# One of three on-chip transfers per sequence moved from SyncE's queue to ScalarE's

### Which function is being tuned?

```python
x = layernorm(x + attention_A(x))                  # rotary, bias, no mask
y = x + attention_B(layernorm(x, ln1_w))           # causal
y = y + moe(layernorm(y, ln2_w))                   # top 2 of 8, gelu
return layernorm(x + y)
# in both attentions, per head of 8 columns, for 256 queries and 256 keys:
#   softmax(q @ k.T / sqrt(8)) @ v
```

### Which lines change?

A step `send` is added to the list, ahead of the first `max` of each sequence of A and B. In it ScalarE waits for what the third transfer reads and overwrites, and issues that transfer on its own queue. SyncE's `pack` issues the first two only. The order of all other steps is as it was.

```diff
 ORDER = """
 ...
-... | A exp 0 4 | W load 4 | A max 1 7 | A xpb 2 | W busy 6 | A pack 2 | A qk 3 1 | A exp 0 5 | A max 2 0 | A pv 0 0
+... | A exp 0 4 | W load 4 | A max 1 7 | A xpb 2 | W busy 6 | A pack 2 | A qk 3 1 | A exp 0 5 | A send 2 | A max 2 0 | A pv 0 0
 ...
-... | A exp 1 4 | A v 3 | A mt 2 0 | A max 3 0 | A ot 0
+... | A exp 1 4 | A v 3 | A mt 2 0 | A send 3 | A max 3 0 | A ot 0
 ...
-... | A pv 3 1 | B mt 0 0 | W load 9 | A exp 3 5 | B max 1 0
+... | A pv 3 1 | B mt 0 0 | W load 9 | A exp 3 5 | B send 1 | B max 1 0
 ...
 """
 ...
+        def part_move(u, part):
+
+            halves = (slice(0, 4, 2), slice(1, 3), slice(0, 4, 3))[part]
+            flat = qs[u][:, :, :, :].rearrange("p w a n -> p (w a) n")
+            return qk[u][part:P:LANES, :, :, :].rearrange("p q w n -> p (q w) n"), flat[:, halves, :]
 ...
-                    flat = qs[u][:, :, :, :].rearrange("p w a n -> p (w a) n")
-                    for part, halves in enumerate((slice(0, 4, 2), slice(1, 3), slice(0, 4, 3))):
+                    for part in range(2):
                         if part == 1:
 ...
-                        sp.dma_start(qk[u][part:P:LANES, :, :, :].rearrange("p q w n -> p (q w) n"), flat[:, halves, :]).then_inc(packed[s][u], 16)
+                        sp.dma_start(*part_move(u, part)).then_inc(packed[s][u], 16)
 ...
+                if step == "send":
+                    act.wait_ge(scaled[u], 2)
+                    if s == "A":
+                        for w in range(2):
+                            act.wait_ge(parted[w], u + 1)
+                    else:
+                        act.wait_ge(a_free, a_done("A", "exp", u, CHUNKS - 1))
+                        act.wait_ge(d_free, d_done("B", "qk", u))
+                    act.dma_start(*part_move(u, PARTS - 1)).then_inc(packed[s][u], 16)
```

More of the change, by code:

```diff
@@ L46 @@
 W vals 1 | W wide 0 | W busy 1 | A split 1 | A xpb 0 | A qk 0 0 | A in 1 | A qk 0 1 | A in 2 | A qk 1 0 | A qk 1 1
[L47 to L80, removed]
+A v 0 | W split 2 | A in 3 | W bias 0 | A send 0 | A max 0 0 | A max 0 1 | A max 0 2 | A v 1 | A max 0 3 | A max 0 4
@@ new lines @@
+A max 0 5 | A max 0 6 | A max 0 7 | A xpb 1 | A send 1 | A max 1 0 | A qk 2 0 | A qk 2 1 | W load 2 | W busy 2
+A mt 0 0 | A max 1 1 | W busy 3 | A mt 0 1 | W vals 2 | A max 1 2 | A max 1 3 | W busy 4 | W load 3 | W busy 5
+A exp 0 0 | A max 1 4 | A exp 0 1 | A max 1 5 | A v 2 | A exp 0 2 | A max 1 6 | A qk 3 0 | A exp 0 3 | A exp 0 4
+W load 4 | A max 1 7 | A xpb 2 | W busy 6 | A pack 2 | A qk 3 1 | A exp 0 5 | A send 2 | A max 2 0 | A pv 0 0
+A mt 1 0 | A exp 0 6 | A max 2 1 | A max 2 2 | A pv 0 1 | A exp 0 7 | A max 2 3 | A pv 0 2 | A max 2 4 | A pack 3
@@ new lines @@
+A exp 1 0 | A max 2 5 | A pv 0 3 | A exp 1 1 | A max 2 6 | W load 5 | W load 6 | A exp 1 2 | A split 2 | A exp 1 3
+A max 2 7 | A ut 0 | A exp 1 4 | A v 3 | A mt 2 0 | A send 3 | A max 3 0 | A ot 0 | A exp 1 5 | A max 3 1 | A pv 1 0
+A max 3 2 | A exp 1 6 | A max 3 3 | A pv 1 1 | A split 3 | A exp 1 7 | W vals 3 | A exp 2 0 | A proj 0 | W load 7
+A max 3 4 | A exp 2 1 | A pv 1 2 | A exp 2 2 | A pv 1 3 | A exp 2 3 | A exp 2 4 | A z 0 | A max 3 5 | A ut 1 | B in 0
+A exp 2 5 | A max 3 6 | A max 3 7 | B pack 0 | A ot 1 | B qk 0 | A proj 1 | A pv 2 0 | A z 1 | A exp 2 6 | A exp 2 7
@@ new lines @@
+A pv 2 1 | A pv 2 2 | A mt 3 0 | A pv 2 3 | B send 0 | B max 0 0 | B pack 1 | B v 0 | B max 0 1 | B max 0 2 | B in 1
+A exp 3 0 | B max 0 3 | W load 8 | A ut 2 | A exp 3 1 | B max 0 4 | B qk 1 | A exp 3 2 | B max 0 5 | A pv 3 0
+A exp 3 3 | B max 0 6 | A ot 2 | B max 0 7 | A exp 3 4 | A pv 3 1 | B mt 0 0 | W load 9 | A exp 3 5 | B send 1
+B max 1 0 | A xpb 3 | B max 1 1 | A exp 3 6 | B max 1 2 | B max 1 3 | B exp 0 0 | A proj 2 | A exp 3 7 | B pack 2
+A pv 3 2 | B exp 0 1 | B max 1 4 | B max 1 5 | A pv 3 3 | B exp 0 2 | B exp 0 3 | A z 2 | B max 1 6 | B in 2
@@ new lines @@
+B pv 0 0 | B exp 0 4 | B exp 0 5 | B max 1 7 | B qk 2 | B pv 0 1 | B mt 1 0 | B exp 0 6 | B exp 0 7 | A ut 3
+W busy 7 | B v 1 | B v 2 | A ot 3 | B pv 0 2 | B pv 0 3 | B exp 1 0 | B exp 1 1 | B send 2 | B max 2 0 | B exp 1 2
+B max 2 1 | B exp 1 3 | B max 2 2 | B exp 1 4 | B exp 1 5 | B pack 3 | A proj 3 | B pv 1 0 | B max 2 3 | B exp 1 6
+B ut 0 | W busy 8 | W busy 9 | A z 3 | B exp 1 7 | B max 2 4 | B in 3 | B pv 1 1 | B max 2 5 | B qk 3 | B max 2 6
+B max 2 7 | W split 3 | W busy 10 | B pv 1 2 | B pv 1 3 | B mt 2 0 | B ut 1 | W split 4 | B ot 0 | B send 3
@@ new lines @@
+B max 3 0 | B v 3 | B exp 2 0 | B max 3 1 | B ot 1 | B exp 2 1 | B max 3 2 | B exp 2 2 | B max 3 3 | B exp 2 3
+B exp 2 4 | B max 3 4 | B exp 2 5 | B max 3 5 | B max 3 6 | B mt 3 0 | B pv 2 0 | B max 3 7 | B exp 2 6 | B exp 2 7
+B proj 0 | B pv 2 1 | B mt 3 1 | B exp 3 0 | B exp 3 1 | B pv 2 2 | B pv 2 3 | B exp 3 2 | B exp 3 3 | B z 0 | B ut 2
+B exp 3 4 | B proj 1 | B exp 3 5 | M in 0 | B pv 3 0 | B exp 3 6 | B exp 3 7 | B pv 3 1 | M logits 0 | M up 0 0
+M up 0 1 | M rank 0 | M route 0 | M tanh 0 | B z 1 | M up 0 2 | B pv 3 2 | M turn 0 | B pv 3 3 | M gate 0 0
@@ new lines @@
+M gate 0 1 | M in 1 | W busy 11 | M cut 0 0 | M gate 0 2 | B ut 3 | M cut 0 1 | M cut 0 2 | M up 0 3 | B ot 2
+M up 1 0 | M logits 1 | M tanh 1 | M gate 0 3 | M rank 1 | M route 1 | M down 0 0 | M up 1 1 | M down 0 1 | B proj 2
+M down 0 2 | M turn 1 | B ot 3 | M cut 1 0 | M gate 1 0 | B z 2 | M gate 1 1 | M cut 1 1 | M down 0 3 | B proj 3
+M in 2 | M up 1 2 | M up 1 3 | M gate 1 2 | M gate 1 3 | M down 1 0 | M rank 2 | M route 2 | M logits 2 | M cut 1 2
+M up 2 0 | M down 1 1 | M tanh 2 | B z 3 | M up 2 1 | M down 1 2 | M turn 2 | M in 3 | M gate 2 0 | M gate 2 1
@@ L81 @@
+M cut 2 0 | M cut 2 1 | M down 1 3 | M proj 0 | M up 2 2 | M up 2 3 | M logits 3 | M gate 2 2 | M cut 2 2 | M gate 2 3
+M up 3 0 | M up 3 1 | M down 2 0 | M down 2 1 | M rank 3 | M tanh 3 | M route 3 | M proj 1 | M down 2 2 | M turn 3
+M gate 3 0 | M gate 3 1 | M gate 3 2 | M end 0 | M cut 3 0 | M end 1 | M cut 3 1 | M down 2 3 | M up 3 2 | M up 3 3
+M down 3 0 | M gate 3 3 | M proj 2 | M down 3 1 | M down 3 2 | M down 3 3 | M end 2 | M proj 3 | M end 3
 """
```

### What does the profiler show before the change?

The page is one execution under the profiler, slowest core; times in us unless marked ns, Lnnn a source line. Parts: engine busy times, 40 slices in busy tenths (PEclk is TensorE's granted clock), DMA queues, the critical chain, the costliest instruction groups (busy, mean ns, idle before and its releaser), DMA issues.

```text
span 191.7 us, 4646 instructions; the slowest of 8 cores (187.5 to 191.7 us)
## 1 busy us (share of the span) xinstructions
PE 170.0 (89%) x1857; PEld 107.5 (56%) x1857; DVE 152.7 (80%) x291; ACT 113.5 (59%) x182; POOL 92.0 (48%) x119
## 2 busy tenths in 40 slices
PE   8764699798998699999999989999999999998980
PEld 5551355443444354445646544566887887886860
DVE  7699999799989477797388999764868897986753
ACT  3230016668796535968784896998745755855400
POOL 6069526280050600037479278891571970953611
PEclk9997579999999957999999999999999999999998
DMA  5632305216200200520200200000000000000020
GB/s 128 153 99 56 110 1 134 65 56 140 57 5 0 87 0 0 142 55 3 84 3 0 89 2 4 1 3 0 3 0 0 5 0 3 0 0 2 18 68 27
DMA packets 12080, 7.69 MB, mean 40 GB/s; under 512 B 1929, under 2 KB 11914, under 8 KB 12058
## 3 DMA queue, kind: packets, MB, share of 16 engines
q1 hardware_dynamic: 11770, 7.06, 13.6%
q10 hardware_dynamic: 288, 0.33, 0.8%
HBM read 3.65 MB, written 0.52 MB: 22 GB/s over the span
## 4 chain that ended last, share of the span: by engine, by line
PE 51%; DVE 27%; ACT 10%; issue 7%; DMA 3%; POOLq 0%; POOL 0%; ACTq 0%; DVEq 0%
PE psum L582 13%; DVE mx L865 12%; PE psum L702 10%; PE psum L686 5%; ACT pt L543 5%; PE psum L660 5%; PE psum L656 4%; DMA pt<-in_w_a 3%; DVE hid L921 3%; PE psum L726 2%; DVE rot L847 2%; PE psum L711 2%; PE psum L773 2%; PE psum L587 2%; PE psum L755 2%
## 5 line engine op out<-in xcount | busy, mean ns | idle before, releaser
L543 ACT ACTIVATE pt<-psum 128x1024 f32<-128x1024 f32 (+1 forms) x64 | 55.8, 917 | 12.7 <-PE psum L686 12.6
L865 DVE TENSOR_REDUCE mx<-psum 128x4 bf16<-128x1024 f32 x32 | 37.1, 1218 | 2.3 <-PE psum L656 2.2
L868 DVE TENSOR_REDUCE mx<-psum 128x6 bf16<-128x768 f32 x32 | 29.4, 954 | 8.8 <-PE psum L660 8.6
L656 PE MATMUL psum<-qk 31*128 31x256 f16 (+1 forms) x256 | 23.3, 277 | 8.8 <-DVE mx L865 2.4
L484 POOL TENSOR_TENSOR cuts<-hid,cuts 128x1024 f16<-128x1024 f32 x11 | 23.3, 2134 | 16.0 <-ACT cuts L568 16.0
L463 POOL TENSOR_SCALAR_AFFINE_SELECT pt<-pt 128x512 f32<-128x512 f32 x32 | 20.2, 642 | 21.7 <-ACT pt L543 21.1
L702 PE MATMUL psum<-pt,v 128*32 128x256 f32 (+1 forms) x512 | 30.1, 358 | 0.1
L469 POOL TENSOR_TENSOR rstd<-ve,halfc 128x2 f32<-128x2 f32 (+1 forms) x12 | 9.8, 816 | 34.4 <-DVE ve L888 20.0
L921 DVE TENSOR_TENSOR hid<-hid,psum 128x1024 f32<-128x1024 f32 x16 | 19.0, 1216 | 6.0 <-ACT hid L559 3.8
L582 PE MATMUL psum<-xs,w1s 128*128 128x256 f16 x192 | 22.6, 273 | 0.0
L686 PE MATMUL psum<-qk 32*128 32x256 f16 (+1 forms) x256 | 19.6, 263 | 1.2 <-DVE mx L865 0.7
(11 more groups left out here) (115 smaller groups left out, 261.8 us busy)
## 6 DMA issues: line engine op xcount, KB each, us to landing
qk<-qs SPq DMA_DIRECT2D x24, 128.0 KB, 2.2
hid<-in_w SPq DMA_DIRECT2D x8, 128.0 KB, 2.7
w2s<-in_w SPq DMA_DIRECT2D x8, 128.0 KB, 2.8
xin<-in_x SPq DMA_DIRECT2D x4, 128.0 KB, 5.0
out<-z SPq DMA_DIRECT2D x4, 128.0 KB, 1.8
ropes<-in_rope SPq DMA_DIRECT2D x1, 256.0 KB, 4.6
pt<-in_w_a ACTq DMA_DIRECT2D x1, 192.0 KB, 5.8
pt<-in_w_b SPq DMA_DIRECT2D x1, 192.0 KB, 3.5
```

What stands on the lines that cost most here:

```text
L543: act.activation(pt[pt_at[at] % PT_SLOTS][:, :, 0:n], src, ACT.Exp, scale=SCALE).then_inc(a_free, 1)
L656: last = pe.matmul(ps[:, to:to + keys], qk[u][g:g + DATA, q, 0, qt * P:(qt + 1) * P], qk[u][g:g + DATA, q, 1, 0:keys], start=s == "A" or q ...
L865: dve.tensor_reduce(mx[u][:, 1:3, heads], ps[:, :].rearrange("p (h t n) -> p t h n", t=TILES, h=2), AX.X, ALU.max).then_inc(d_free, 1)
L868: dve.tensor_reduce(mx[u][:, :, heads], blocks, AX.X, ALU.max).then_inc(d_free, 1)
```

### What were the times without the change?

| what | before |
|---|---|
| time, median of 3 runs | 193.26 us (192.21 to 193.53) |
| time of the profiled execution | 193.37 us |
| span of its slowest core (core 2) | 191.7 us (cores 187.5 to 191.7) |
| TensorE busy | 170.0 us, 89% |
| VectorE busy | 152.7 us, 80% |
| ScalarE busy | 113.5 us, 59% |
| GpSimd busy | 92.0 us, 48% |
| transfers qk from qs | 24 issues, all on SyncE |
| the chain that ended last | TensorE 51%, VectorE 27%, ScalarE 10%, issue 7%, DMA 3% |

### What did the forecast say?

It took TensorE's wait for the late third transfer as the cost: 9 us in three sequences plus 6 us in three more, less about 4, gives plus 11 us. Predicted 204.3 us, range 198.5 to 209.

### Faster or slower?

Run time went up by 13.2%.

| what | before | after |
|---|---|---|
| time, median | 193.28 us | 217.82 us (217.44 to 221.21) |
| ratio, with 95% interval | 1 | 1.132 (1.120 to 1.144) |
| time of the profiled execution | 193.37 us | 221.21 us |
| span of its slowest core | 191.7 us | 219.5 us |
| TensorE busy | 170.0 us | 185.2 us |

The time lies outside the predicted range, on the side that was forecast. Some executions of a kernel are slower than the rest: the ratio is estimated from the fast ones alone, so it is not the quotient of the two medians, and the profiled execution of the changed kernel was a slow one, 3.4 us above the median.

The account below looks back on a forecast made before the run.

Parts of the forecast that it names:

- the side that was forecast: Whole kernel: slower by over 1%, given a chance of 0.93.
- That the transfer would land after TensorE wants it, and in which sequences: Score products: third transfer late in A's third and fourth and B's last five sequences, by 2 to 3.6 us; first two free.
- The sum of the waits: TensorE's waits for the moved transfer: 9 us read off plus 6 us estimated, 15 us in all.
- the deduction: About 4 us taken back from the 15 us of TensorE's waits, leaving plus 11 us.
- the three sequences it could read: A's third and fourth and B's second sequence: TensorE waits of 2.1, 3.3 and 3.6 us.
- two grounds for the deduction: ScalarE may issue up to 1 us early each time; part of a stall falls on waits TensorE had; together about 4 us.
- a stall was priced as waiting only: TensorE's stalls before the maxima: counted by length, 15 us, most of it reaching the end.
- The rival named: Transfers queue on SyncE; a second queue lands the last 0.6 us sooner, giving 192.5 us; faster by over 1%: 0.03.
- the whole forecast: Whole kernel: plus 11 us from late transfers, after the 4 us taken back.

### Why was the prediction wrong in size?

The main cause: the moved transfer starts only when ScalarE comes to it, and TensorE, which needs it at once, stands still 2.4 to 4.1 us in each of six sequences. Those idle stretches cost twice. As waiting they cost about 13.5 us, and about 11 through the granted clock behind them, the share of TensorE's full 2.4 GHz that the chip allows it at a time. That is shown by two runs. With products of constants in five of the waits, and the transfers issued as late as ever, the kernel took 206.89 us instead of 217.82. With the transfers issued by ScalarE too, but as soon as their data were ready, it took 193.43 us, against 192.46 us of the kernel before. The 217.82 us were measured apart from the others, when the kernel before took 193.28 us, so the split is good to about 1 us.

- **That the transfer would land after TensorE wants it, and in which sequences: right.** Ahead of the first two sequences TensorE waited 1.1 and 0.9 us, and before the change 1.4 and 0.8. At the other six it waited 2.4 us or more.
- **The sum of the waits: nearly right before the deduction, too low after it.** The prediction added 15 us (2.1, 3.3 and 3.6 us for the three sequences it could read, 2 us for each of the others) and took 4 back. On the slowest core the six waits were 16.2 us, and 2.8 us of standing at these places had been there before. That leaves 13.4 us: 1.3, 2.5 and 4.1 for the three, and 5.6 for the others. The run with filled waits and the one with early transfers give the same, 206.89 - 193.43 = 13.5 us. So of the two grounds for the deduction both hold, but they were worth less than 4 us. ScalarE did issue the transfer up to 1 us early (once 0.09 us after the exponential ahead of it had begun), and 2.8 us fell on waits that were there; against that, one transfer took 3.9 us on this core and not 2.2. In a run with one late transfer alone, all of the 6.5 us that its stretch lost were in the time of the kernel: nothing was made up later.
- **The step that failed: a stall was priced as waiting only.** The sum had no term for what TensorE does after it has stood still. Around two of the waits the granted clock had a mean of 0.67, where it was 1.00 in the same work before, and TensorE's busy time for the same 1857 products rose from 170.0 to 185.2 us on the slowest core, in an execution that took 3.4 us more than the median. The missing term measured 217.82 - 206.89 = 10.9 us, as much as the whole forecast. The kernel before had the hint: its granted clock was below 0.8 in five of the 40 slices of its span, and one stretch, with an idle 1.5 us at the change from A to B, had a mean of 0.77.
- **The rival named, a gain because a second queue brings the last transfer in sooner: did not show.** With the eight transfers issued early on ScalarE's queue the ratio to the kernel before was 1.004 (0.998 to 1.009). Their median from issue to landing was 2.9 us there, and 2.2 us with all on SyncE. The eight issues of 0.6 us on ScalarE's queue cost nothing that could be measured either.

The Trainium skill, page "DMA: Bandwidth & Descriptors", section "Rules for kernel authors", says to issue a transfer early, compute, and wait for its semaphore late, since the fixed setup cost then overlaps. The runs agree: the same transfers on the same queue took 193.43 us issued early and 217.82 us issued late. The same page of the Trainium skill, section "Issuing engines are not separate DMA queues", says that issuing from several engines only saves the sequencer's time for the issue. The run with the early transfers on ScalarE's queue agrees, at 1.004 times the kernel before.

### What carries over to other kernels?

In this kernel the queue on which the transfer was issued mattered less than its place in the issuing engine's order (193.43 us early and 217.82 us late, on the same queue). Put a transfer where its data become ready, not directly ahead of its consumer, and not behind an engine that lags the consumer. Price a stall of TensorE twice, as its length and as the slower products behind it; here one stall of 3.3 us in a busy stretch cost 6.5 us. If a wait can't be removed, try filling it with products of constants: here that got the second part back, 10.9 us.

### What did the runs show that was not expected?

- **The clock fell with idle stretches of 2.5 us.** Stretches that hold an idle 2.46 or 4.06 us had a mean of 0.67; with idle 0.46 us behind products of constants it stayed at 1.00. The Trainium skill, page "TensorE: Matmul & The Clock Gate", section "What's actually happening", says that the throttled state is the default and activity releases it; the trace agrees, as products of constants kept the clock up.
- **A stretch can have paid already.** At the change from A to B, TensorE stood idle for 1.51 us before the change and 2.42 us after it, and still the same 138 products took 14.64 us instead of 15.00. The granted clock was low there before the change too, 0.77, and had a mean of 0.88 after it. Why it was higher after the longer wait was not tested. Before, then after:

```profile
66.95 0.34 PE L656 MATMUL psum<-qk 31*128 31x256 f16 x4 [1.51 <-issue]
...
64.40:79.40 15.00, 13.47 (x138) 6.54 (x139) 10.07 (x15) 7.68 (x14) 2.85 (x4) 0.77 0.15 42
```

```profile
76.51 0.34 PE L671 MATMUL psum<-qk 31*128 31x256 f16 x4 [2.42 <-issue]
...
73.00:87.64 14.64, 12.18 (x138) 6.11 (x139) 9.91 (x15) 7.68 (x14) 2.89 (x4) 0.88 0.16 42
```

- **ScalarE's queue runs ahead of its engine.** At A's fourth sequence the transfer was issued at 51.67 us, while the copies ahead of it in ScalarE's order started at 51.96 and 52.27:

```profile
51.67 0.60 ACTq L567 DMA_DIRECT2D qk<-qs  x1
51.96 0.47 ACT L538 ACTIVATE v<-psum 128x128 f32<-128x128 f32 x2
52.27 0.36 ACT L542 ACTIVATE mt<-psum 16x256 f16<-16x256 f32 x1
```

- **SyncE's order has a price too.** With the transfer back on SyncE and held until ScalarE reached the same point, the kernel took 228.37 us, 10.6 us more than the 217.82 us with ScalarE issuing it (measured apart). Its first score product came 5.2 us later, behind the transfers of the next sequence, and one transfer came 1.75 us later behind two weight loads.
